# A fused perceiver layer on one core: another order within an attention step, on GpSimd and VectorE

## The chip, the core and the metric

One core of a Trainium2 chip runs the whole program. It has TensorE for matmuls and transposes (it writes only to the accumulator memory PSUM), VectorE, ScalarE, GpSimd (called Pool in the code and in the profile) and SyncE, whose queue issues nearly all DMAs. Each engine works through its own list of instructions in order, and the engines meet only at semaphores. The metric is the device time of one execution in microseconds; the median of three runs counts.

## The reference

For 128 batches of 32 tokens with width 128, three sublayers follow each other, each added to its input:

```
x = x + xattn(layernorm(x), ctx)      # linear attention over 257 context tokens, with its own layernorm
x = x + attn(layernorm(x))            # relative-position self attention
x = x + ffn(layernorm(x))             # 8 experts, best 2, and 2 shared ones

# attn, 16 heads of 8 columns
score = (einsum('bthd,bshd->bhts', q + u_bias, k) + rel_shift(einsum('bthd,phd->bhtp', q + v_bias, p))) / sqrt(8)
ctx   = einsum('bhts,bshd->bthd', softmax(score), v)
out   = ctx @ Wout.T + bout
```

## The kernel before

The 4096 tokens are 32 tiles of 128 rows; a tile is 4 batches of 32 tokens. All work is in software pipelines that are written out fully, and the order of each engine's instructions is the order in which the code names them. There are three stages. `cross` does the first sublayer and the projections for the second. `attend` does the self attention and starts at step `MERGE` = 33 of `cross`, whose last steps are interleaved with the first of `attend`. `feed` does the experts and starts when all 32 tiles of attention have been added to x.

`attend(i)` is one step. In it each engine works on several tiles of different age; `on(k)` means that tile i-k exists. This is what one tile passes through, with the step in which each part is issued:

- TensorE, step t: 32 small score matmuls (L984) into PSUM. They wait until the sum of the tile before has been read out.
- VectorE, step t: the scores plus the position scores (L756, the sum), and the maximum per head (L764).
- GpSimd, step t: scores minus maximum (L459).
- ScalarE, step t+1: the exponential (L567).
- TensorE, step t+2: four transposes of it (L1003); ScalarE, step t+2: their copy to SBUF (L562).
- GpSimd and ScalarE, step t+2: the value blocks. The 128x128 values of a tile are spread by four copies into a block buffer `v_blk` with two slots, heads 0 and 1 on GpSimd (L314) and heads 2 and 3 on ScalarE (L313). They wait until the slot's last user, the output matmuls of tile t-2, is done.
- TensorE, step t+3: 32 output matmuls (L1019). They wait for the copied transposes (step t+2 of ScalarE) and for all four value copies.
- VectorE, step t+4: reciprocal and normalization (L741, L746).
- TensorE, step t+5: a transpose (L996); ScalarE, step t+5: its copy (L557); TensorE, step t+6: the output projection (L1009).
- VectorE, step t+6: the addition to x (L761, the residual). The transpose L996 of the next step waits for it.

Until tile 31 is through, TensorE also makes the position scores (`positions`, L963) of one tile per step, and ScalarE stores them (`keep_positions`, L501). In the first 12 steps of `attend` this still runs (position tiles 20 to 31); after it, steps 12 to 31 have attention alone.

The order within a step before:

- TensorE: L984 (tile i), L996 (i-5), L1003 (i-2), L1009 (i-6), L1019 (i-3), L963.
- VectorE: L741, L746 (i-4), L756 (i), L761 (i-6), L764 (i).
- GpSimd: L459 (i), L314 twice (i-2).
- ScalarE: L313 twice (i-2), L557 (i-5), L562 (i-2), L567 (i-1), L501.

The wait of the output matmuls:

```
if on(3):
    pe.wait_ge(et_done, j - 2)
    pe.wait_ge(vblk_pool, 2 * (j - 2))
    pe.wait_ge(vblk_act, j - 2)
    pe.wait_ge(v_done, min(j + MERGE - 4, TILES))
    if on(4):
        pe.wait_ge(cn_done, j - 3)
```

Of the kernel before, what the change touches and what calls it, by code (L numbers as in the profile page):

```python
# [8 lines left out]
NB, S, D = 128, 32, 128  # L9
S2 = 257  # L10
ARENA = 11400
HEADS, HD = 16, 8
P = 128
# [7 lines left out]
KB = GROUPS - 1  # L21
POS_AT = 13
MERGE = TILES + 1
PR = 4
HG = P // S
POS = 2 * S - 1
# [38 lines left out]
def perceiver_kernel(nc, x, ctx_main, ctx_last, mask, weights, rows, out, pos_scratch, piece_scratch):  # L65
# [9 lines left out]
    with ctx:  # L75
# [216 lines left out]
        def cap(count):  # L292

            return min(count, TILES) if isinstance(count, int) else count
# [107 lines left out]
        @block.gpsimd  # L402
        def _(pool):
            pool.memset(calm[:], 0.0).then_inc(calm_set, 1)
            pool.memset(half[:], -0.5).then_inc(half_set, 1)
            pool.memset(clw[:], 0.0).then_inc(ones_set, 1)
            pool.memset(clm[:], 0.0).then_inc(ones_set, 1)
            pool.memset(c_sb[:, :, :, :, D:GW], 1.0).then_inc(ones_set, 1)
            pool.memset(cl_piece[:, 0:1, D:GW], 1.0).then_inc(last_ones_set, 1)
            pool.memset(cl_piece[:, 1:PIECES, D:GW], 0.0).then_inc(last_ones_set, 1)  # L410
            pool.memset(k_blk[:, 0], 0.0).then_inc(zeros_set, 1)
            pool.wait_ge(half_set, 1)

            def cross(i, slot, on):
                other = (slot + 1) % 2
                if on(5):
                    pool.wait_ge(yn_done, i - 4)
                    pool.tensor_tensor(fin[:, other, :], yn[:, other, :], ROW("ln_g"), ALU.mult).then_inc(fin_mul, 1)
                    pool.wait_ge(fin_mul, i - 4)
                    pool.tensor_tensor(fin2[:, other, :], fin[:, other, :], ROW("ln_b"), ALU.add).then_inc(fin_add, 1)  # L420
                    pool.wait_ge(fin_add, i - 4)
                    pool.tensor_tensor(at(x_all, i - 5), at(x_all, i - 5), fin2[:, other, :], ALU.add).then_inc(x_new, 1)
                if on(6):
                    pool.wait_ge(ve2_done, i - 5)
                    pool.tensor_tensor(rs2[:, slot:slot + 1], ve2[:, slot:slot + 1], half[:], ALU.pow).then_inc(rs2_done, 1)  # L425
                if on(0):
                    pool.wait_ge(ve1_done, i + 1)
                    pool.tensor_tensor(rs1[:, slot:slot + 1], ve1[:, slot:slot + 1], half[:], ALU.pow).then_inc(rs1_done, 1)
                if on(4):
                    pool.wait_ge(ven_done, i - 3)  # L430
                    pool.tensor_tensor(rsn[:, slot:slot + 1], ven[:, slot:slot + 1], half[:], ALU.pow).then_inc(rsn_done, 1)
                if is_step(i, 1):
                    pool.wait_ge(rows_in, 16)
                if on(1):
                    pool.wait_ge(x1_done, i)
                    pool.tensor_tensor(at(x1b, (i - 1) % 8), x1[:, other, :], ROW("xbo"), ALU.add).then_inc(x1b_done, 1)
                if on(7):
                    if is_step(i, 7):
                        pool.wait_ge(abo_set, 1)
                    pool.wait_ge(xn_done, i - 6)  # L440
                    pool.tensor_tensor(at(x_all, i - 7), at(x_all, i - 7), abo_row[:], ALU.add).then_inc(xb_done, 1)
                for g in range(1, KB):
                    if is_step(i, g):
                        pool.memset(k_blk[:, g], 0.0).then_inc(zeros_set, 1)
                if is_step(i, KB):
                    pool.memset(v_blk[:], 0.0).then_inc(zeros_set, 1)
                if is_step(i, KB + 1):
                    pool.wait_ge(zeros_set, KB + 1)
                    for s in range(2):
                        pool.tensor_copy(v_blk[:, s, :, :, 32:OW].rearrange("p b g o -> p (b g) o"),  # L450
                                         W("ones4").unsqueeze(1).broadcast_to([P, BT * HG, 4])).then_inc(zeros_set, 1)

            def attend(i, n, on):
                slot = n % 2
                if on(0):
                    pool.wait_ge(mx_done, i + 1)
                    if on(2):
                        pool.wait_ge(e_done, i - 1)
                    pool.tensor_tensor(z_sb[:, slot, :].rearrange("p (h j) -> p h j", h=HEADS), sc[:, slot, :].rearrange("p (h j) -> p h j", h=HEADS),  # L459
                                       mx[:, slot, :].unsqueeze(2).broadcast_to([P, HEADS, S]), ALU.subtract).then_inc(z_done, 1)  # L460
                if on(2):
                    if is_step(i, 2):
                        pool.wait_ge(zeros_set, KB + 3)
                    if on(4):
                        pool.wait_ge(o_ps, i - 3)
                    pool.wait_ge(v_done, i - 1)
                    spread_values(pool, 0, i - 2, slot).then_inc(vblk_pool, 1)
                    pool.wait_ge(z_done, cap(i + 1))
                    pool.wait_ge(vblk_pool, 2 * (i - 2) + 1)
                    spread_values(pool, 1, i - 2, slot).then_inc(vblk_pool, 1)  # L470
                    pool.wait_ge(vblk_pool, 2 * (i - 2) + 2)

            merged(cross, 7, attend, MERGE + 2, 2)

            def gate(i, slot, on):
                if on(0):
                    pool.wait_ge(ve3_done, i + 1)
                    pool.tensor_tensor(rs3[:, slot:slot + 1], ve3[:, slot:slot + 1], half[:], ALU.pow).then_inc(rs3_done, 1)  # L478
                if on(2):
                    pool.wait_ge(sg_done, i - 1)  # L480
                    pool.wait_ge(gates_done, i - 1)
                    pool.tensor_tensor(sgg[:, slot, :].rearrange("p (e n) -> p e n", e=EXPERTS), sg[:, slot, 0:FR].rearrange("p (e n) -> p e n", e=EXPERTS),  # L482
                                       gates[:, slot, :].unsqueeze(2).broadcast_to([P, EXPERTS, HID]), ALU.mult).then_inc(sgg_done, 1)

            pipeline(pool, gate, 2)

        @block.scalar
        def _(act):
# [13 lines left out]

            def cross(i, slot, on):

                if on(POS_AT + 1):
                    keep_positions(i - POS_AT - 1)
                if on(0):
                    act.wait_ge(xt_ps, i + 1)
# [31 lines left out]
            def attend(i, n, on):  # L540
# [3 lines left out]
                if on(2):  # L544
                    if on(4):
                        act.wait_ge(o_ps, i - 3)
                    act.wait_ge(v_done, i - 1)
                    if is_step(i, 2):
                        act.wait_ge(zeros_set, KB + 3)
                    for h in range(2, HG):  # L550
                        last = spread_values(act, h, i - 2, slot)
                    last.then_inc(vblk_act, 1)
                if on(5):
# [9 lines left out]
                if on(1):  # L563
                    act.wait_ge(z_done, i)
                    if on(3):
                        act.wait_ge(et_ps, i - 2)
                    act.activation(e_sb[:, other, :], z_sb[:, other, :], ACT.Exp, scale=1.0 / math.sqrt(HD)).then_inc(e_done, 1)  # L567

            merged(cross, POS_AT + 1, attend, MERGE, 5)
            act.activation(warm[:], half[:], ACT.Silu)  # L570
# [28 lines left out]
        def _(dve):  # L599
# [137 lines left out]
            def attend(i, n, on):  # L737
# [11 lines left out]
                if on(0):  # L749
                    dve.wait_ge(s_ps, i + 1)  # L750
                    u = i // UT
                    if i % UT == 0:
                        dve.wait_ge(pos_in[u % UPG], 16 * BT * (u // UPG + 1))
                    if on(2):
                        dve.wait_ge(z_done, i - 1)
                    dve.tensor_tensor(sc[:, slot, :].rearrange("p (g n) -> p g n", g=HG), s_ps_t,  # L756
                                      pos_sb[:, u % UPG, i % UT, :].rearrange("p (g n) -> p g n", g=HG), ALU.add).then_inc(sc_done, 1)
                if on(6):
                    dve.wait_ge(a_ps, i - 5)
                    dve.wait_ge(xb_done, i - 5)  # L760
                    dve.tensor_tensor(at(x_all, i - 6), a_ps_t, at(x_all, i - 6), ALU.add).then_inc(x_att, 1)  # L761
                if on(0):
                    dve.wait_ge(sc_done, i + 1)
                    dve.tensor_reduce(mx[:, slot, :], heads(sc[:, slot, :]), AX, ALU.max).then_inc(mx_done, 1)  # L764
            merged(cross, 9, attend, MERGE + 2, 6)

            def feed(i, slot, on):
# [71 lines left out]
        def _(pe):  # L839
# [127 lines left out]
            def attend(j, n, on):  # L967
# [41 lines left out]
                    mm(a_ps_t, cnt[:, slot, :], W("awo"), start=True, stop=True).then_inc(a_ps, 1)  # L1009
                if on(3):  # L1010
                    pe.wait_ge(et_done, j - 2)
                    pe.wait_ge(vblk_pool, 2 * (j - 2))
                    pe.wait_ge(vblk_act, j - 2)
                    pe.wait_ge(v_done, min(j + MERGE - 4, TILES))
                    if on(4):
# [122 lines left out]
```

## Time and profile before

| | |
|---|---|
| median of 3 runs | 468.46 us (467.53 to 471.03) |
| the profiled execution | 471.76 us, span 469.6 us |
| mean granted TensorE clock | 0.960 |
| busy share TensorE, VectorE, ScalarE, GpSimd | 93%, 75%, 48%, 50% |
| first and last score matmuls of attention start | 222.09 us, 318.19 us |
| last residual of attention | 330.81 us |

The span is the time from the first to the last instruction; 2.16 us of the profiled execution lie outside it. Times in the rows below are microseconds from the start of the span. In a row of the timeline stand the start, the duration, the engine, the line, the operation with what it writes and reads, the number of instructions merged into the row, and in brackets the idle time of the engine just before it and what ended it by the profile's inference. PEld is TensorE's weight load, which overlaps the matmuls.

### The profile page before, as it was taken

The page shows a single profiled execution, that of the slowest core. Times are in us where ns is not written, and L with a number is a line of the kernel's source. Part 1 is how long each engine was busy: PE and PEld are TensorE (multiplying, and loading weights), DVE is VectorE, ACT ScalarE, POOL GpSimd, SP SyncE. Part 2 cuts the span into 40 slices and gives each one's busy share as a digit, 9 for nine tenths or more (in the row PEclk, how much of TensorE's full clock was granted, in tenths as well). Part 3 has the DMA queues.
Part 4 walks back from the last instruction along what each step waited for, and adds up shares of the span by engine and source line. Part 5 has one row for each costly group of instructions (what it writes and reads, how often), then busy time and mean ns, then how long its engine had stood idle before and what let it go on. Part 6 is the DMA issues. An engine that isn't in the chain of part 4 may idle for free.

```text
span 469.6 us, 18886 instructions
## 1 busy us (share of the span) xinstructions
PE 435.0 (93%) x7202; PEld 339.9 (72%) x7202; DVE 353.0 (75%) x1457; ACT 227.2 (48%) x645; POOL 235.9 (50%) x433
## 2 busy tenths in 40 slices
PE   6999999999999999998698878787699999999996
PEld 6988999988888888885354556554377677777675
DVE  6877777776667766666555668875699999999994
ACT  1123444444455444553667868876344444444442
POOL 5756666665655556644535355664233433333331
PEclk8899999999999999997759989999799999999999
DMA  5786333355434678342236553300000000000000
GB/s 157 236 226 184 97 94 95 95 140 157 141 105 123 165 217 246 102 121 62 91 118 174 144 147 107 92 5 3 1 13 17 19 17 14 17 18 17 19 19 23
DMA packets 50409, 45.09 MB, mean 96 GB/s; under 512 B 3792, under 2 KB 42384, under 8 KB 50192
## 3 DMA queue, kind: packets, MB, share of 16 engines
q1 hardware_dynamic: 49920, 43.79, 32.4%
q8 instruction: 58, 0.95, 0.9%
q14 instruction: 31, 0.25, 0.2%
q10 hardware_dynamic: 400, 0.10, 0.1%
HBM read 31.19 MB, written 10.58 MB: 89 GB/s over the span
## 4 chain that ended last, share of the span: by engine, by line
PE 84%; ACT 6%; issue 5%; DVE 3%; POOL 1%; DMA 0%; ACTq 0%; DVEq 0%; POOLq 0%
PE psum L1059 8%; PE psum L862 7%; PE psum L863 6%; PE psum L932 6%; PE psum L1048 6%; PE psum L1049 6%; PE psum L963 4%; PE psum L1037 3%; PE psum L1045 3%; PE psum L928 3%; PE psum L943 3%; PE psum L912 3%; PE psum L1019 3%; PE psum L984 2%; PE psum L1003 2%
## 5 line engine op out<-in xcount | busy, mean ns | idle before, releaser
L478 POOL TENSOR_TENSOR arena<-arena,half 128x1 f32<-128x1 f32 x32 | 17.5, 548 | 83.6 <-DVE arena L826 83.6
L459 POOL TENSOR_TENSOR arena<-arena 128x512 f32<-128x512 f32 x32 | 33.5, 1047 | 43.6 <-DVE arena L764 43.6
L862 PE MATMUL psum<-arena 128*128 128x129 f32 x256 | 53.1, 289 | 0.0
L720 DVE SCALAR_TENSOR_TENSOR arena<-row_sb,arena,psum 128x128 f32<-128x128 f32 x128 | 36.6, 377 | 17.5 <-PE psum L932 17.4
L863 PE MATMUL psum<-arena 128*128 128x129 f32 x256 | 49.5, 274 | 0.0
L501 ACT ACTIVATE pos_st<-psum 128x512 f32<-128x512 f32 x32 | 19.1, 597 | 54.3 <-PE psum L963 54.2
L425 POOL TENSOR_TENSOR arena<-arena,half 128x1 f32<-128x1 f32 x32 | 17.5, 548 | 51.9 <-DVE arena L679 51.9
L1059 PE MATMUL psum<-w_sb,arena 128*128 128x128 f32 x320 | 41.1, 275 | 1.7 <-ACT arena L579 1.7
L862 PEld LDWEIGHTS psum<-arena 128*128 128x128 f32 x256 | 40.4, 198 | 1.0 <-DMA arena<-piece_scratch 0.2
L1059 PEld LDWEIGHTS psum<-w_sb,arena 128*128 128x128 f32 x320 | 38.4, 192 | 2.8 <-ACT arena L579 2.2
L863 PEld LDWEIGHTS psum<-arena 128*128 128x128 f32 x256 | 38.9, 192 | 0.0
L482 POOL TENSOR_TENSOR arena<-arena 128x512 f32<-128x512 f32 x32 | 33.3, 1042 | 5.4 <-DVE arena L834 5.4
L779 DVE TENSOR_SCALAR arena<-x_all,arena 128x128 f32<-128x128 f32 x32 | 30.5, 954 | 5.9 <-POOL arena L478 1.7
L932 PE MATMUL psum<-w_sb,arena 128*128 128x128 f32 x256 | 33.8, 275 | 0.0
L1048 PE MATMUL psum<-w_sb,arena 128*128 128x512 f32 x64 | 33.5, 605 | 0.0
L1049 PE MATMUL psum<-w_sb,arena 128*128 128x512 f32 x64 | 32.8, 593 | 0.0
L585 ACT ACTIVATE arena<-arena 128x1 f32<-128x1 f32 x32 | 6.5, 203 | 52.1 <-DVE arena L795 52.1
L932 PEld LDWEIGHTS psum<-w_sb,arena 128*128 128x128 f32 x256 | 31.2, 192 | 0.0
L756 DVE TENSOR_TENSOR arena<-psum,pos_sb 128x512 f32<-128x512 f32 x32 | 22.0, 689 | 10.4 <-PE psum L984 10.3
L705 DVE TENSOR_TENSOR arena<-psum,w_sb 128x128 f32<-128x128 f32 x32 | 9.3, 291 | 27.3 <-PE psum L921 27.3
L578 ACT ACTIVATE arena<-psum 128x512 f32<-128x512 f32 x32 | 19.1, 597 | 21.2 <-PE psum L1041 21.2
L864 PE MATMUL psum<-arena 128*128 128x129 bf16 x128 | 28.2, 220 | 0.0
(149 smaller groups left out, 1244.7 us busy)
## 6 DMA issues: line engine op xcount, KB each, us to landing
arena<-in_ctx_main SPq DMA_DIRECT2D x32, 512.0 KB
pos_scratch<-pos_st SPq DMA_DIRECT2D x32, 256.0 KB, 3.2
pos_sb<-pos_scratch SPq DMA_DIRECT2D x64, 128.0 KB, 2.9
k_blk<-k_all SPq DMA_DIRECT2D x64, 32.0 KB
out_x<-x_all SPq DMA_DIRECT2D x32, 64.0 KB, 1.5
pos_sb<-in_mask SPq DMA_DIRECT2D x1, 1028.0 KB, 5.1
arena<-piece_scratch SPq DMA_DIRECT2D x64, 9.1 KB
w_sb<-in_weights SPq DMA_DIRECT2D x1, 964.0 KB, 7.1
```

Source lines behind the costliest of these rows:

```text
L459: pool.tensor_tensor(z_sb[:, slot, :].rearrange("p (h j) -> p h j", h=HEADS), sc[:, slot, :].rearrange("p (h j) -> p h j", h=HEADS), mx[:, ...
L482: pool.tensor_tensor(sgg[:, slot, :].rearrange("p (e n) -> p e n", e=EXPERTS), sg[:, slot, 0:FR].rearrange("p (e n) -> p e n", e=EXPERTS), ...
L720: dve.scalar_tensor_tensor(t_sb[:, slot, b, :], ROW("xbv"), g_sb[:, slot, b, D:GW], t_bank[:, b * D:(b + 1) * D], ALU.mult, ALU.add).then_ ...
L756: dve.tensor_tensor(sc[:, slot, :].rearrange("p (g n) -> p g n", g=HG), s_ps_t, pos_sb[:, u % UPG, i % UT, :].rearrange("p (g n) -> p g n" ...
L779: dve.tensor_scalar(x3[:, other, :], at(x_all, i - 1), mv3[:, other, 0:1], rs3[:, other:other + 1], ALU.subtract, ALU.mult).then_inc(x3_do ...
L862: mm(o, c_sb[:, slot, b, 0, 0:D], c_sb[:, slot, b, 0, :], start=True, stop=False)
L863: mm(o, c_sb[:, slot, b, 1, 0:D], c_sb[:, slot, b, 1, :], start=False, stop=False)
L864: last = mm(o, clw[:, slot, b, 0:D], clm[:, slot, b, :], start=False, stop=True)
L932: last = mm(t_bank[:, b * D:(b + 1) * D], g_sb[:, slot, b, 0:D], W("xwv"), start=True, stop=True)
L1048: mm(bank[0][:, :], x3t[:, other, :], W("w1"), start=True, stop=True).then_inc(w1_ps, 1)
L1049: mm(bank[1 + 6 * other][:, :], x3t[:, other, :], W("w3"), start=True, stop=True).then_inc(w3_ps, 1)
L1059: last = mm(bank[5][:, 0:D], ht[:, other, c * P:(c + 1) * P], W("w2")[:, c * D:(c + 1) * D], start=(c == 0), stop=(c == CHUNKS - 1))
```

## The change

Within a step of `attend`, GpSimd now makes the value blocks of tile i-2 before the subtraction of tile i, and VectorE takes the maximum of tile i before the residual of tile i-6. On ScalarE `keep_positions` moves from the beginning of the next step of `cross` to the end of the step of `attend`. The number of heads that GpSimd copies gets a name, `POOL_HEADS`, and stays 2. Between its two value copies GpSimd waits for the subtractions of the earlier tiles, and in the first steps for its own earlier additions (`xb_done`).

```
 # GpSimd, attend
-                if on(0):
-                    pool.wait_ge(mx_done, i + 1)
-                    if on(2):
-                        pool.wait_ge(e_done, i - 1)
-                    pool.tensor_tensor(z_sb[...], sc[...], mx[...], ALU.subtract).then_inc(z_done, 1)
                 if on(2):
...
                     pool.wait_ge(v_done, i - 1)
                     spread_values(pool, 0, i - 2, slot).then_inc(vblk_pool, 1)
-                    pool.wait_ge(z_done, cap(i + 1))
-                    pool.wait_ge(vblk_pool, 2 * (i - 2) + 1)
-                    spread_values(pool, 1, i - 2, slot).then_inc(vblk_pool, 1)
-                    pool.wait_ge(vblk_pool, 2 * (i - 2) + 2)
+                    pool.wait_ge(z_done, min(i, TILES))
+                    if i <= 3:
+                        pool.wait_ge(xb_done, i + MERGE + 2 - 6)
+                    pool.wait_ge(vblk_pool, POOL_HEADS * (i - 2) + 1)
+                    for h in range(1, POOL_HEADS):
+                        spread_values(pool, h, i - 2, slot).then_inc(vblk_pool, 1)
+                    pool.wait_ge(vblk_pool, POOL_HEADS * (i - 1))
+                if on(0):
+                    pool.wait_ge(mx_done, i + 1)
+                    if on(2):
+                        pool.wait_ge(e_done, i - 1)
+                    pool.tensor_tensor(z_sb[...], sc[...], mx[...], ALU.subtract).then_inc(z_done, 1)
 # ScalarE, cross and attend
-                if on(POS_AT + 1):
+                if on(POS_AT + 1) and i <= MERGE:
                     keep_positions(i - POS_AT - 1)
...
                     act.activation(e_sb[:, other, :], z_sb[:, other, :], ACT.Exp, ...).then_inc(e_done, 1)
+                if i + MERGE - POS_AT < TILES:
+                    keep_positions(i + MERGE - POS_AT)
 # VectorE, attend, after the sum
+                if on(0):
+                    dve.wait_ge(sc_done, i + 1)
+                    dve.tensor_reduce(mx[:, slot, :], heads(sc[:, slot, :]), AX, ALU.max).then_inc(mx_done, 1)
                 if on(6):
                     dve.wait_ge(a_ps, i - 5)
                     dve.wait_ge(xb_done, i - 5)
                     dve.tensor_tensor(at(x_all, i - 6), a_ps_t, at(x_all, i - 6), ALU.add).then_inc(x_att, 1)
-                if on(0):
-                    dve.wait_ge(sc_done, i + 1)
-                    dve.tensor_reduce(mx[:, slot, :], heads(sc[:, slot, :]), AX, ALU.max).then_inc(mx_done, 1)
 # TensorE, attend
-                    pe.wait_ge(vblk_pool, 2 * (j - 2))
+                    pe.wait_ge(vblk_pool, POOL_HEADS * (j - 2))
```

## Rows read from the trace of the kernel before

**Rows 1.** Windows of two stretches of attention: with positions, and without.

```profile
249.30:267.30 18.00, 15.65 (x455) 8.81 (x451) 10.88 (x27) 13.26 (x31) 7.82 (x16) 1.00 0.57 149
267.30:320.50 53.20, 43.55 (x1428) 30.76 (x1420) 40.44 (x99) 42.39 (x101) 31.09 (x60) 0.97 0.30 84
```

The columns are the stretch, its length, the busy time and number of instructions of PE, PEld, DVE, ACT and POOL, the granted clock, the DMA share and GB/s.

**Rows 2.** Source view of L1019: what ended its idle time (us, times).

```profile
  ACT arena L562: 14.5, 28
```

**Rows 3.** Timeline, 298.8 to 303.8 us, two steps without positions.

```profile
298.81 0.49 PE L1009 MATMUL psum<-w_sb,arena 128*128 128x128 f32 x2
...
299.34 0.29 DVE L761 TENSOR_TENSOR x_all<-psum,x_all 128x128 f32<-128x128 f32 x1 [0.29 <-PE psum L1009]
...
299.55 0.68 DVE L764 TENSOR_REDUCE arena<-arena 128x16 f32<-128x512 f32 x1
...
300.36 1.05 POOL L459 TENSOR_TENSOR arena<-arena 128x512 f32<-128x512 f32 x1 [0.68 <-DVE arena L764]
...
301.35 0.69 POOL L314 COPY v_blk<-v_all 32x128 f32<-32x128 f32 x2
...
302.14 0.47 PE L1019 MATMUL psum<-v_blk,arena 128*32 128x36 f32 x32 [0.34 <-ACT arena L562]
...
302.54 0.51 PE L984 MATMUL psum<-k_blk,qu_all 32*32 32x128 f32 x32
...
302.99 0.33 PE L996 MATMUL psum<-w_sb,arena 128*128 128x128 f32 x1
...
303.15 0.60 PE L1003 MATMUL psum<-w_sb,arena 128*128 128x128 f32 x4
303.23 0.69 DVE L756 TENSOR_TENSOR arena<-psum,pos_sb 128x512 f32<-128x512 f32 x1
303.35 0.28 ACT L557 ACTIVATE arena<-psum 128x128 f32<-128x128 f32 x1
...
303.68 0.49 PE L1009 MATMUL psum<-w_sb,arena 128*128 128x128 f32 x2
303.79 0.60 ACT L562 ACTIVATE arena<-psum 128x512 f32<-128x512 f32 x1 [0.16 <-PE psum L1003]
```

**Rows 4.** Timeline, 293.8 to 294.9 us, a step after a hitch.

```profile
293.78 0.59 ACT L562 ACTIVATE arena<-psum 128x512 f32<-128x512 f32 x1
...
294.12 0.69 POOL L314 COPY v_blk<-v_all 32x128 f32<-32x128 f32 x2
...
294.88 0.38 PEld L1019 LDWEIGHTS psum<-v_blk,arena 128*32 128x32 f32 x32 [0.64 <-ACT arena L562]
```

**Rows 5.** Timeline, 309.6 to 311.8 us, one turn of ScalarE.

```profile
309.66 0.60 ACT L562 ACTIVATE arena<-psum 128x512 f32<-128x512 f32 x1 [0.16 <-PE psum L1003]
...
310.28 0.63 ACT L567 ACTIVATE arena<-arena 128x512 f32<-128x512 f32 x1
...
310.94 0.62 ACT L313 ACTIVATE v_blk<-v_all 32x128 f32<-32x128 f32 x2
...
311.58 0.28 ACT L557 ACTIVATE arena<-psum 128x128 f32<-128x128 f32 x1
311.76 0.59 ACT L562 ACTIVATE arena<-psum 128x512 f32<-128x512 f32 x1
```

**Rows 6.** Timeline, 254.1 to 255.3 us, a step with positions.

```profile
254.17 0.69 POOL L314 COPY v_blk<-v_all 32x128 f32<-32x128 f32 x2
...
254.82 0.49 PE L1009 MATMUL psum<-w_sb,arena 128*128 128x128 f32 x2 [0.23 <-ACT arena L557]
255.24 0.35 PEld L1019 LDWEIGHTS psum<-v_blk,arena 128*32 128x32 f32 x32
```

**Rows 7.** Timeline of PE, two hitches inside the score matmuls.

```profile
277.01 0.47 PE L984 MATMUL psum<-k_blk,qu_all 32*32 32x128 f32 x19 [1.62 <-issue]
...
308.51 0.41 PE L984 MATMUL psum<-k_blk,qu_all 32*32 32x128 f32 x6 [0.62 <-issue]
```

**Rows 8.** Timeline of PE, score matmuls after the longest hitch.

```profile
279.16 0.73 PE L984 MATMUL psum<-k_blk,qu_all 32*32 32x128 f32 x32
...
282.09 0.53 PE L984 MATMUL psum<-k_blk,qu_all 32*32 32x128 f32 x32
```

More of the change, by code:

```diff
@@ L23 @@
 MERGE = TILES + 1
+POOL_HEADS = 2
 PR = 4
@@ L454, in attend @@
                 slot = n % 2
-                if on(0):
-                    pool.wait_ge(mx_done, i + 1)
-                    if on(2):
-                        pool.wait_ge(e_done, i - 1)
-                    pool.tensor_tensor(z_sb[:, slot, :].rearrange("p (h j) -> p h j", h=HEADS), sc[:, slot, :].rearrange("p (h j) -> p h j", h=HEADS),
-                                       mx[:, slot, :].unsqueeze(2).broadcast_to([P, HEADS, S]), ALU.subtract).then_inc(z_done, 1)
                 if on(2):
@@ L467, in attend @@
                     spread_values(pool, 0, i - 2, slot).then_inc(vblk_pool, 1)
-                    pool.wait_ge(z_done, cap(i + 1))
-                    pool.wait_ge(vblk_pool, 2 * (i - 2) + 1)
-                    spread_values(pool, 1, i - 2, slot).then_inc(vblk_pool, 1)
-                    pool.wait_ge(vblk_pool, 2 * (i - 2) + 2)
+                    pool.wait_ge(z_done, min(i, TILES))
[9 more added lines that the diff above has]
+                        pool.wait_ge(e_done, i - 1)
+                    pool.tensor_tensor(z_sb[:, slot, :].rearrange("p (h j) -> p h j", h=HEADS), sc[:, slot, :].rearrange("p (h j) -> p h j", h=HEADS),
+                                       mx[:, slot, :].unsqueeze(2).broadcast_to([P, HEADS, S]), ALU.subtract).then_inc(z_done, 1)
             merged(cross, 7, attend, MERGE + 2, 2)
@@ L549, in attend @@
                         act.wait_ge(zeros_set, KB + 3)
-                    for h in range(2, HG):
+                    for h in range(POOL_HEADS, HG):
                         last = spread_values(act, h, i - 2, slot)
```

## The prediction, made before the changed kernel was run

> **What bounds the kernel now.** I read the windows first. Attention after the position scores are done, 267.30 to 320.50 us, holds 20 steps in 53.20 us [rows 1], 2.66 us each, and in it no engine is full: ScalarE is busy 42.39 / 20 = 2.12 us per step, VectorE 40.44 / 20 = 2.02, GpSimd 31.09 / 20 = 1.55. TensorE's 43.55 / 20 = 2.18 counts pipelined matmuls side by side. So a loop of waits sets the pace, and the next thing to read is what each engine waits for.
>
> The source view of the output matmuls L1019 says that ScalarE's copy L562 ended their idle time, 28 entries over matmuls and weight loads, 14.5 us [rows 2]. The code speaks against that name: the output matmuls of step j use tile j-3, whose transposes were copied one step earlier. What else do they wait for? GpSimd's value copies of tile j-3, issued by GpSimd in its step j-1, behind the subtraction of tile j-1. Where a hitch has pulled the two candidates apart the timeline decides. L562 ends at 293.78 + 0.59 = 294.37, L314 at 294.12 + 0.69 = 294.81, and the weight load starts at 294.88 [rows 4]: 0.51 us after the one, 0.07 us after the other. In the undisturbed pair of steps it is the same 0.1 us after L314 (301.35 + 0.69 = 302.04, matmul at 302.14) [rows 3]. So GpSimd is the releaser.
>
> That gives the loop, start to start [rows 3]: L1009 to the residual L761 0.53, to the maximum L764 0.21, to the subtraction L459 0.81, to the value copies L314 0.99, to L1019 0.79, to the scores L984 0.40, to the transpose L996 0.45, to ScalarE's copy L557 0.36, to L1009 0.33. The sum is 4.87 us, from 298.81 to 303.68, and it covers two steps, since L1019 of step j hangs on GpSimd's step j-1. An undisturbed step is thus 2.43 us. The other 0.23 us of the mean are hitches (1.62 and 0.62 us in [rows 7]) and the slower steps behind them.
>
> With position scores it is another loop: there L314 ends at 254.86, 0.38 us before the weight load of L1019 at 255.24, which comes 0.42 us behind L1009, and L1009 itself waited for ScalarE's L557 [rows 6]. GpSimd is not in it.
>
> **The change part by part.** No instruction of work is added or removed, none changes its size; only places move.
>
> *GpSimd's order.* The value copies of tile i-2 (0.69 us) come ahead of the subtraction of tile i. They need only the slot, free since the output matmuls of step i-1, and fill time in which GpSimd sat idle for the maximum (0.68 us before L459 [rows 3]). L1019 gets them a good step before it needs them; the loop above is cut at L459 to L314. What is late next? I rebuild the loops from the same rows. The longest goes through ScalarE: L557 to L1009 0.33 [rows 3], L1009 to L1019 0.42 with nothing between [rows 6], L1019 to L984 0.40, to L996 0.45, to L1003 0.16, to L562 0.64 [rows 3], to the exponential L567 0.62, to L313 0.66, to L557 0.64 [rows 5]. Sum 4.32, again over two steps, since the L562 reached is that of the next step: 2.16 us per step. ScalarE on its own, back to back, turns in 311.76 - 309.66 = 2.10 us [rows 5], VectorE in about the 2.02 us of its busy time. So the step falls from 2.43 to 2.16, by (4.87 - 4.32) / 2 = 0.275 us, and ScalarE is nearly full.
>
> The subtraction now stands behind the copies. Queued behind it on GpSimd is nothing but the next step; its reader, the exponential, is issued by ScalarE one step later. The copies end 0.69 us after their slot is free, about when the maximum arrives, so I cost this at nothing. If the cover were gone, the price would be at most 0.69 us on that path, of which a whole step (2.16) less the 1.05 of L459 is spare.
>
> *VectorE's order.* The maximum moves ahead of the residual, so it no longer waits for L1009: with the sum at 303.23 and lasting 0.69, it could begin at about 303.94 instead of behind the residual. Alone this edit would cut the same old loop at L1009 to L764. Together with the first it cuts what is already cut, so it adds nothing; the two are not summed. It has a cost: the residual comes after the maximum, at 303.94 + 0.68 = 304.62 and ends at 304.91, and the transpose L996 of the next step waits for it. In the new pace that is due at 302.99 + 2.16 = 305.15 [rows 3]. 0.24 us are spare, less a semaphore's way of about 0.1. Bounds of the edit: a loss of nothing to 0.1 us per step, and a gain of nothing. I take nothing.
>
> *The added waits.* Between its two copies GpSimd waits for subtractions up to tile i-1, done a step before, and for its own additions (`xb_done`) in steps 2 and 3. Both are behind it in its own queue order. Cost nothing; bounds zero and the 0.1 us that a semaphore takes, inside time in which GpSimd is idle.
>
> *ScalarE.* `keep_positions` of tile i+20 stood first in step i+34 of `cross`, directly behind `attend(i)`; now it stands last in `attend(i)`. Between the two places lies no instruction, so ScalarE's list is the same. The same holds for `POOL_HEADS` = 2. Cost nothing, no range.
>
> *Where it counts.* The 12 steps with positions run in the other loop and stay as they are, and so do `cross` and `feed`. The stretch without them has steps 12 to 31, and step 32 still makes output matmuls that wait for GpSimd: 20 turns. 20 x 0.275 = 5.5 us, less some 0.2 us since not every one of them ran in the pure loop (those behind the long hitch were held by TensorE's clock [rows 8]): 5.3 us. The profiled execution would come to 471.76 - 5.3 = 466.5 us, its span to 464.3. It lies 3.3 us over the median of the runs; the saving doesn't depend on that, so the median is 468.46 - 5.3 = 463.2 us.
>
> **A rule against the trace.** TensorE stops inside the score matmuls for 1.62 and 0.62 us with nothing to wait for [rows 7], which looks like code that hasn't arrived. The Trainium skill (Runtime: NRT & Kernel Launch, Instruction fetch mechanics) says that the fetch is sequential and hidden, because instructions are dispatched more slowly than they are brought in. By the rule a faster step would make no such hitches; the trace doesn't agree that there are none.
>
> **The rivals.**
> - *The change finds nothing to cut:* L562 really is the releaser, as the view has it. For it speaks [rows 2], against it [rows 4]. Then 0: 468.5 us. Chance 0.06.
> - *Code comes at its own pace.* If TensorE's instructions arrive at fixed times, steps that run faster only lengthen the next hitch. The last hitch ended at 308.51 [rows 7]; only the turns after it, about 6, keep their 0.275 us: 1.7 us, 466.8 us. For it: the hitches exist. Against it: in the 31 us between the two rows lie some 12 steps, nearly all without one, so supply isn't the pace in general. Chance 0.12.
> - *VectorE becomes the bound.* With the residual last, VectorE waits for L1009 at the end of each step with the next reciprocal, normalization and sum queued behind it. If it keeps the 0.29 us wait that it has now [rows 3] on top of its 2.02 us, plus the way of its own semaphores, a step takes 2.3 to 2.35: a gain of about 0.1 x 20 = 2.0 us, 466.5 us. Against it: the maximum's 0.68 us now lie ahead of the residual and cover that wait. Chance 0.12.
> - *Slower: TensorE's clock.* After the 1.62 us hitch TensorE ran at its lower level: the score matmuls took 0.73 us instead of 0.51, and a step 282.09 - 279.16 = 2.93 us [rows 8]. If the new rhythm left it at the 1.2 GHz level through the stretch, 20 steps would take 58.6 us instead of 53.2: +5.4, 473.9 us. It begins to cost more than the change gives when over about 7 of 20 steps run so (5.3 / (2.93 - 2.16)). Against it: TensorE waits less than before, and the stretch has a mean of 0.97 [rows 1]. Chance 0.04.
>
> **How the numbers follow.** My forecast, 2.16 us per step, has the remaining 0.66. Its own range is 461.4 to 464.4 us: down to a gain of 4.1 us if the residual's spare is used up in some steps, up to 7 us if the steps behind the hitches shorten too (2.93 us in [rows 8]). The rivals on the short side lie at 466.5 to 468.5. To leave out no more than 2 in 10 the range has to hold the two middle rivals: 461.2 to 467.0 us. A change within 1% (4.7 us) is about what a measurement of this kernel can't tell from none. Faster by over 1% means below 463.8: the larger part of the forecast's 0.66, 0.57. The rest of it and three rivals give 0.38 for within 1%. Slower by over 1% gets the clock's 0.04 and a hundredth for a mishap: 0.05.
>
> **What the changed profile would show.** Right, if in the stretch without positions the starts of L1019 alternate around 2.16 us, L314 starts about 0.5 us after the start of L1019 and before L459, L1019 follows L1009 by 0.42 us with no idle time named, ScalarE's four lines run nearly back to back, and the last residual moves from 330.8 to about 325.5, and if the scores of step 12 still start near 267.3, where the stretch without positions begins [rows 1]. Wrong, if the steps stay at 2.43 (the first rival), if the "issue" gaps inside L984 grow (the second), if L761 or L741 now holds up L996 or L756 (the third), or if the clock row of this stretch falls below 0.9 (the fourth). The number itself would be wrong also if the end of attention moves as forecast and the start of the experts, which waits on late weights and on nothing else of this, did not move with it.

## The result, and the profile after

Over 20 runs of each, before and after side by side, the changed kernel takes 467.43 us (465.69 to 470.46) and the kernel before 469.96 (467.53 to 474.43): ratio 0.9941, 95% interval 0.9922 to 0.9960. The change gives 2.8 us (1.9 to 3.7), about half of the 5.3 us that were forecast. The 467.43 us lie 0.4 above the stated range of 461.2 to 467.0; on the median of 468.46 that the forecast started from, the same saving would give 465.7 us instead of 463.2. The profiled execution took 466.37 us with a span of 464.4.

The two profiled executions differ by 5.2 us of span, and most of the surplus over 2.8 isn't the change. The first score matmul starts at 220.65 instead of 222.09 us, which is `cross`, untouched. From there to that of step 12 it is 43.93 instead of 45.23 us, with the granted clock between 235 and 250 us at 0.85 instead of 0.69. From the scores of step 12 to the last residual, where the change works, it is 60.61 (264.58 to 325.19) instead of 63.49 us (267.32 to 330.81): 2.88 us. `feed` is 0.4 us longer.

The windows of the two stretches that answer to [rows 1] (stretch, length, busy of PE, PEld, DVE, ACT, POOL, clock, DMA share, GB/s):

```profile
246.58:264.58 18.00, 15.88 (x485) 9.02 (x484) 11.76 (x28) 13.70 (x32) 8.74 (x16) 1.00 0.57 153
264.58:315.07 50.49, 43.26 (x1428) 29.88 (x1420) 40.50 (x98) 41.40 (x101) 30.22 (x60) 1.00 0.31 89
```

The same 1428 matmul records take 50.49 instead of 53.20 us, and no engine is busy for more than 43.26 of them. The source view of the output matmuls (now L1025) answers to [rows 2]: what ended their idle time is no longer ScalarE, and what is left has no releaser.

```profile
  issue: 3.5, 10
```

One loop of the changed kernel in the timeline. Its lines are L561 (was L557), L1015 (L1009), L1025 (L1019), L990 (L984), L1002 (L996), L1009 (L1003), L566 (L562), L571 (L567), L314 (ScalarE's value copies), and on GpSimd L315 (value copies) and L474 (subtraction).

```profile
281.09 0.28 ACT L561 ACTIVATE arena<-psum 128x128 f32<-128x128 f32 x1
...
281.42 0.49 PE L1015 MATMUL psum<-w_sb,arena 128*128 128x128 f32 x2 [0.29 <-ACT arena L561]
...
281.84 0.47 PE L1025 MATMUL psum<-v_blk,arena 128*32 128x36 f32 x32
...
282.23 0.52 PE L990 MATMUL psum<-k_blk,qu_all 32*32 32x128 f32 x32
...
282.69 0.33 PE L1002 MATMUL psum<-w_sb,arena 128*128 128x128 f32 x1
...
282.85 0.60 PE L1009 MATMUL psum<-w_sb,arena 128*128 128x128 f32 x4
...
283.16 0.69 POOL L315 COPY v_blk<-v_all 32x128 f32<-32x128 f32 x2
...
283.49 0.60 ACT L566 ACTIVATE arena<-psum 128x512 f32<-128x512 f32 x1
...
283.94 0.47 PE L1025 MATMUL psum<-v_blk,arena 128*32 128x36 f32 x32
...
284.11 0.63 ACT L571 ACTIVATE arena<-arena 128x512 f32<-128x512 f32 x1
...
284.33 0.49 PE L990 MATMUL psum<-k_blk,qu_all 32*32 32x128 f32 x29
284.47 1.05 POOL L474 TENSOR_TENSOR arena<-arena 128x512 f32<-128x512 f32 x1 [0.62 <-DVE arena L766]
...
284.77 0.62 ACT L314 ACTIVATE v_blk<-v_all 32x128 f32<-32x128 f32 x2
...
285.79 0.40 PE L990 MATMUL psum<-k_blk,qu_all 32*32 32x128 f32 x3 [0.97 <-issue]
```

From L561 to L314 the steps are 0.33, 0.42, 0.39, 0.46, 0.16, 0.64, 0.62, 0.66, the forecast's to 0.01 us. L1025 follows L1015 by 0.42 us with no idle time, and the L1025 shown here comes 2.10 us before the next. That is not the usual distance: of the 21 from 266.77 to 319.17 us three are 2.09 or 2.10 and nine 2.36 or 2.37. The last line is the new thing: after 29 of the 32 passes of the scores TensorE stops for 0.97 us, waiting for nothing. The profile has such stops all along (timeline of PE, those inside a group of L990 or L1025):

```profile
272.85 0.47 PE L990 MATMUL psum<-k_blk,qu_all 32*32 32x128 f32 x19 [0.92 <-issue]
...
277.73 0.27 PE L1025 MATMUL psum<-v_blk,arena 128*32 128x36 f32 x6 [0.55 <-issue]
...
290.78 0.48 PE L990 MATMUL psum<-k_blk,qu_all 32*32 32x128 f32 x22 [0.35 <-issue]
...
295.51 0.28 PE L1025 MATMUL psum<-v_blk,arena 128*32 128x36 f32 x9 [0.45 <-issue]
...
303.72 0.41 PE L990 MATMUL psum<-k_blk,qu_all 32*32 32x128 f32 x6 [0.96 <-issue]
...
312.91 0.32 PE L1025 MATMUL psum<-v_blk,arena 128*32 128x36 f32 x12 [0.18 <-issue]
```

What to see: the splits. The stops of [rows 7] had 19 and 6 passes behind them; here stand the same 19 and 6, and new ones between. A step has 71 passes (32 of the scores, 1, 4, 2, and 32 of the output matmuls; the trace shows each of the 16 fp32 matmuls of a group as two). Counted out, from the 19 behind 272.85 to the 6 behind 277.73 lie 19 + 39 in one step and 65 in the next, 123 passes; to 285.79 another 248, then 123, 123, 248 and 246. They all lie at multiples of 123 to 124 passes. That is 1111 passes from 272.85 to 312.91 in 40.06 us: 4.47 us per 124. In the kernel before, from 277.01 to 308.51 [rows 7], it is 865 passes in 31.50 us: 4.52. The forecast step of 2.16 us would want 124 passes in 3.77 us, and the old one of 2.43 already wanted them in 4.24. So both kernels stood at the same pace of about 4.5 us per 124 passes. One entry doesn't fit the count: 0.18 us at 307.01 in the kernel before, in front of L1019. Whether code that comes at its own pace or the waits set the time is what the experiments had to tell apart.

### The profile page after: what moved, and what is told of

The parts are those of the page before. It is cut to its first block, busy times and chain, and to the rows that moved or that the text cites. A ratio compares the mean times of both kernels' runs of the same rounds, so it can differ in the third digit from the quotient of the medians.

```text
span 464.4 us, 18885 instructions
## 1 busy us (share of the span) xinstructions
PE 430.2 (93%) x7202; PEld 334.6 (72%) x7202; DVE 353.6 (76%) x1457; ACT 226.6 (49%) x645; POOL 235.9 (51%) x433
## 4 chain that ended last, share of the span: by engine, by line
PE 80%; issue 6%; ACT 6%; DVE 4%; DMA 2%; POOL 1%; SPq 0%; ACTq 0%; DVEq 0%; POOLq 0%
PE psum L1065 8%; PE psum L868 6%; PE psum L1054 6%; PE psum L1055 6%; PE psum L938 6%; PE psum L869 6%; PE psum L969 4%; PE psum L1043 4%; PE psum L1051 3%; PE psum L934 3%; PE psum L949 3%; PE psum L918 3%; PE psum L1015 2%; ACT v_blk L314 2%; PE psum L990 2%
## 5 line engine op out<-in xcount | busy, mean ns | idle before, releaser
L474 POOL TENSOR_TENSOR arena<-arena 128x512 f32<-128x512 f32 x32 | 33.5, 1048 | 39.0 <-DVE arena L766 39.0
L870 PE MATMUL psum<-arena 128*128 128x129 bf16 x128 | 28.2, 220 | 0.0
```

What stands on the lines that cost most here:

```text
L870: last = mm(o, clw[:, slot, b, 0:D], clm[:, slot, b, :], start=False, stop=True)
```

## The experiments

Twelve runs were made: ten new kernels, one of them twice, and the changed kernel again. "Pace" below is the time per 124 passes between the stops, counted as above.

**One part alone.** First GpSimd's part on the kernel before, then VectorE's. The waits, which move with each part, are left out of these cuts of the code.

```
# pool_only, GpSimd
-                if on(0):
-                    pool.tensor_tensor(z_sb[...], sc[...], mx[...], ALU.subtract).then_inc(z_done, 1)
                 if on(2):
                     spread_values(pool, 0, i - 2, slot).then_inc(vblk_pool, 1)
...
                     spread_values(pool, 1, i - 2, slot).then_inc(vblk_pool, 1)
+                if on(0):
+                    pool.tensor_tensor(z_sb[...], sc[...], mx[...], ALU.subtract).then_inc(z_done, 1)
# dve_only, VectorE
+                if on(0):
+                    dve.tensor_reduce(mx[:, slot, :], heads(sc[:, slot, :]), AX, ALU.max).then_inc(mx_done, 1)
                 if on(6):
                     dve.tensor_tensor(at(x_all, i - 6), a_ps_t, at(x_all, i - 6), ALU.add).then_inc(x_att, 1)
-                if on(0):
-                    dve.tensor_reduce(mx[:, slot, :], heads(sc[:, slot, :]), AX, ALU.max).then_inc(mx_done, 1)
```

> The kernel before with GpSimd's order alone changed. If the value copies were what held the output matmuls, this part carries the whole gain: an undisturbed step falls from 2.43 to 2.16 us, and the ratio to the kernel before is within 0.002 of the whole change's 0.994. If VectorE's part carries it, the ratio is 1.000.

> The kernel before with VectorE's order alone changed. The loop of waits runs through both places (projection to residual to maximum to subtraction to value copies), so opening it at the maximum should give nearly the same: an undisturbed step of about 2.20 us, ratio 0.994 to 0.996. If the two parts added up, each would give about half, 0.997. If the loop was misread and the maximum is not in it: 1.000.

Measured: 0.9934 (0.9908 to 0.9961) and 0.9933 (0.9904 to 0.9963). Each part alone gives all that both give. By itself that would also be so if the two opened different loops and something else capped the gain at 2.8 us. That both open the loop of the prediction is shown by the wait: the idle time of the output matmuls that the view puts down to L562, 14.5 us before [rows 2], is gone in the first kernel and 1.0 us in the second. The stops sit behind the same passes again, with a pace of 4.43 and 4.44 us. This doesn't yet say why the gain is 2.8 and not 5.3.

**Fewer passes of TensorE.** Half the score matmuls left out in the steps 12 to 31, first in the changed kernel, then in both.

```
-                    for b in range(BT):
+                    for b in range(BT if j < 12 else 2):
                         for h in range(HG):
...
                             last = mm(s_ps_t[...], qu_all[...], k_blk[...], start=True, stop=True)
```

> The changed kernel, with the score matmuls of batches 2 and 3 of a tile left out in the steps 12 to 31 (16 instead of 32, so those scores are wrong). Theory of the code supply: TensorE's gaps sit at a fixed count of its instructions, 124 matmuls with their weight loads apart, and a step now has 55 matmuls instead of 71; the gaps move in time, still lie 124 matmuls apart and shrink to under 1 us in sum (4.4 us in the changed kernel), so the time falls by over 4 us. Theory that the gaps are disturbances at certain times (DMA traffic): their sum stays about 4 us and the time falls only by the shorter loop, 20 x 0.11 = 2.2 us.

Measured: 0.9788 (0.9728 to 0.9847), 7 us below the changed kernel's 0.9941, with four runs and so some 3 us of uncertainty. The last stop, 0.27 us, ends at 265.84, 0.8 us before the scores of step 12; in the stretch without positions there is none. Both points are the code supply's.

> The kernel before with the same 16 score matmuls per tile left out in steps 12 to 31. If the change lost its gain to the code supply, then here, where TensorE has 55 matmuls a step and hardly any gap in either order, the two orders differ by the full 20 x (2.43 - 2.15) = 5.6 us: the old order with half the scores runs 5 to 6 us slower than the new order with half the scores. If my count of the loop was too high, they differ by the 2.8 us that the whole change gave.

> The changed kernel with half the scores in steps 12 to 31 again, on the same chip as the old order with half the scores, for the difference of the two. Code supply: ratio to the kernel before near 0.979, against about 0.990 for the old order. Loop overcounted: 0.979 against 0.985.

Measured on one chip: old order 0.9871 (0.9846 to 0.9896), new order 0.9767 (0.9732 to 0.9802). The difference is 0.0104 of 472.7 us, 4.9 us; the two intervals combined make it about 2.9 to 6.9, so the 2.8 us of an overcounted loop lie just outside. The timelines of PE, output matmuls only, first the old order, then the new one:

```profile
291.79 0.56 PE L1019 MATMUL psum<-v_blk,arena 128*32 128x36 f32 x32 [0.37 <-ACT arena L562]
...
294.27 0.47 PE L1019 MATMUL psum<-v_blk,arena 128*32 128x36 f32 x32 [0.39 <-ACT arena L562]
```

```profile
291.95 0.47 PE L1025 MATMUL psum<-v_blk,arena 128*32 128x36 f32 x32
...
294.10 0.47 PE L1025 MATMUL psum<-v_blk,arena 128*32 128x36 f32 x32
...
296.20 0.47 PE L1025 MATMUL psum<-v_blk,arena 128*32 128x36 f32 x32
```

In the old order L1019 still has idle time in front of it in each step (that the view puts it down to L562 is the misnaming of [rows 2]), in the new one none. Each has one stop left in the stretch (0.20 us at 280.57, 0.67 us at 277.33). After it, with 55 passes a step, both orders run free: 2.36 to 2.48 us a step over 13 steps in the old order, 2.09 to 2.16 over the last 14 in the new one. Two steps of the new one take 4.25 us, where the prediction's loop, with 32 passes of the scores, had 4.32. So the loops of the prediction were right, and with the supply out of the way the change is worth about its forecast. Half the passes shorten TensorE's way less than the expectations had it (0.11 us in each step): from L990 to L1002 it is 0.38 instead of 0.46 us, and the loop meets it once in two steps.

**Are the stops other traffic?** The position loads of tiles 20 to 31 left out, and VectorE's wait for them lowered to match.

```
-            for u in range(2 * UPG + 2, UNITS):
-                sp.wait_ge(sc_done, UT * (u - UPG + 1))
-                load_positions(u)
```

> The changed kernel without the loads of the position scores for the tiles 20 to 31 (their sums use what earlier tiles left, so those tiles are wrong). Half of the stretch without positions then has no DMA traffic but code. If the gaps of TensorE come from position loads in the way of its code, their sum falls from 4.4 us to under 2 and the time by 2 to 3 us. If the code comes at its own pace whatever else runs, the gaps and the time stay within 1 us.

Measured: 0.991 (0.9877 to 0.9943), overlapping the changed kernel. Timeline of PE, four of its stops:

```profile
274.48 0.47 PE L987 MATMUL psum<-k_blk,qu_all 32*32 32x128 f32 x19 [1.20 <-issue]
...
287.69 0.40 PE L987 MATMUL psum<-k_blk,qu_all 32*32 32x128 f32 x3 [0.97 <-issue]
...
305.47 0.41 PE L987 MATMUL psum<-k_blk,qu_all 32*32 32x128 f32 x6 [0.96 <-issue]
...
315.22 0.32 PE L1022 MATMUL psum<-v_blk,arena 128*32 128x36 f32 x12 [0.73 <-issue]
```

The same passes, a pace of 40.74 us for 1111, 4.55 us per 124. Without the loads the stops are no smaller, so contention with them isn't the cause.

**A longer loop, a shorter loop.** If the waits set the time, ScalarE's length must show; if the supply does, it must not.

```
# act_pause, behind the exponential
+                if 12 <= i < TILES:
+                    act.activation(pause[:, i:i + 1], half[:], ACT.Exp)
# pool3
-POOL_HEADS = 2
+POOL_HEADS = 3
```

> The changed kernel with one more 128x1 operation of about 0.2 us on ScalarE behind each exponential of steps 12 to 31. ScalarE's own turn grows from 2.10 to 2.30 us, so the undisturbed step grows from 2.16 to 2.30, 20 x 0.14 = 2.8 us, if the waits alone set the time. If the code supply sets it, TensorE's gaps shrink by as much and the time grows by under 1.5 us.

> The changed kernel with three of the four value copies on GpSimd. By the waits ScalarE's part of the loop gets 0.31 us shorter: in the steps with positions 3.19 to 2.88 (12 x 0.31 = 3.7 us), without them 2.16 to about 2.05 (20 x 0.11 = 2.2 us), ratio to the kernel before 0.981. If the code supply limits both stretches (87 passes a step are 3.09 us, 71 passes are 2.52), only about 1.2 us come, 0.991, and TensorE's gaps grow.

> The changed kernel itself, on the same chip as the next three, as their yardstick: ratio to the kernel before 0.994.

Measured: the pause 0.9919 (0.9893 to 0.9945), no slower by this than the changed kernel's 0.9941 and 0.9926, which ran on other chips; 2.8 us more would be about 0.999. Its stops didn't shrink as I had expected: 5.6 us in sum in attention against 4.85, at a pace of 4.53. In the one profiled execution the time from the scores of step 12 to the last residual is 62.97 us, against 60.61 and 61.31 in the two of the changed kernel, so this run alone would prove little. Three heads on GpSimd 0.9918 (0.9883 to 0.9954), the changed kernel beside it 0.9926 (0.9894 to 0.9958): no difference, where the waits promised 5.9 us. The timeline of PE with three heads:

```profile
282.10 0.47 PE L1025 MATMUL psum<-v_blk,arena 128*32 128x36 f32 x32
...
284.15 0.47 PE L1025 MATMUL psum<-v_blk,arena 128*32 128x36 f32 x32
...
288.00 0.40 PE L990 MATMUL psum<-k_blk,qu_all 32*32 32x128 f32 x3 [0.97 <-issue]
...
292.95 0.48 PE L990 MATMUL psum<-k_blk,qu_all 32*32 32x128 f32 x22 [0.63 <-issue]
...
297.91 0.28 PE L1025 MATMUL psum<-v_blk,arena 128*32 128x36 f32 x9 [1.00 <-issue]
...
302.30 0.45 PE L1025 MATMUL psum<-v_blk,arena 128*32 128x36 f32 x28 [0.32 <-issue]
...
306.07 0.41 PE L990 MATMUL psum<-k_blk,qu_all 32*32 32x128 f32 x6 [0.96 <-issue]
```

The free step is 2.05 us, as worked out, and with positions 2.91. But in the stretch without positions a stop stands now at every multiple of 124 passes but one, together with those before it 9.6 us in attention against 4.85 in the changed kernel, and the pace is 4.60. What the loop gained, the stops took.

**More passes.** The output matmuls of one batch issued twice.

```
-                        for b in range(BT):
+                        for b in ((0, 0, 1, 2, 3) if j >= 12 else range(BT)):
                             last = mm(o_ps_t[...], et[...], v_blk[...], start=True, stop=True)
```

> The changed kernel with the four output matmuls of batch 0 issued twice in steps 12 to 34 (each is two passes in the trace, so 79 instead of 71 matmul passes a step; the result is the same). By their own time they lengthen TensorE's way by about 0.1 us, which the loop meets once in two steps: about 1.1 us in all. If code arrives at 4.4 us per 124 passes, a step needs 79 / 124 x 4.4 = 2.80 us instead of 2.52: 5 to 6 us more than the changed kernel, ratio to the kernel before 1.005.

Measured: 0.9993 (0.9969 to 1.0016), 3.2 us over the changed kernel on the same chip, with an uncertainty of nearly 2. That is more than the 1.1 us of the passes' own time and less than the forecast 5 to 6. In the profiled executions the time from the scores of step 12 to the last residual is 66.05 us against 61.31 in the changed kernel beside it, 4.7 us. The stops are at new places in the step and still a fixed count apart:

```profile
296.69 0.46 PE L1025 MATMUL psum<-v_blk,arena 128*32 128x36 f32 x23 [0.71 <-issue]
...
300.71 0.42 PE L990 MATMUL psum<-k_blk,qu_all 32*32 32x128 f32 x9 [0.95 <-issue]
...
305.47 0.32 PE L1025 MATMUL psum<-v_blk,arena 128*32 128x36 f32 x12 [0.35 <-issue]
```

From 23 left of 40 to 9 left of 32 in the step after next there are 23 + 79 + 23 = 125 passes, then 9 + 7 + 79 + 28 = 123, in 8.78 us: 4.39 per 124.

**ScalarE's value copies elsewhere.** Behind the exponential (act_late), and between the transposes' copy and the exponential (act_mid). The waits that move with them are left out.

```
# both: the value copies leave the head of the step
-                if on(2):
-                    for h in range(POOL_HEADS, HG):
-                        last = spread_values(act, h, i - 2, slot)
-                    last.then_inc(vblk_act, 1)
...
# act_mid: they stand here
+                if on(2):
+                    for h in range(POOL_HEADS, HG):
+                        last = spread_values(act, h, i - 2, slot)
+                    last.then_inc(vblk_act, 1)
                 if on(1):
                     act.activation(e_sb[:, other, :], z_sb[:, other, :], ACT.Exp, ...).then_inc(e_done, 1)
# act_late: they stand here
+                if on(2):
+                    for h in range(POOL_HEADS, HG):
+                        last = spread_values(act, h, i - 2, slot)
+                    last.then_inc(vblk_act, 1)
                 if i + MERGE - POS_AT < TILES:
                     keep_positions(i + MERGE - POS_AT)
```

> The changed kernel with ScalarE's two value copies moved behind the exponential of the step. In the 12 steps with positions they leave the loop position scores, store, value copies, transpose copy, projection, output matmuls, and the step falls from 3.19 us to ScalarE's own turn of about 2.75: 12 x 0.4 = 5 us, ratio to the kernel before 0.984. In the steps without positions the cyclic order is the same: nothing. If the code supply limits the steps with positions too (87 matmuls a step at 4.4 to 4.5 us per 124 matmuls is 3.1 us), nearly nothing is gained: 0.993.

> The changed kernel with ScalarE's two value copies between the copy of the transposes and the exponential, so that the store of the position scores no longer waits behind them. By the waits a step with positions falls from 3.19 to 2.8 us: 4.7 us, ratio to the kernel before 0.984. If the code supply limits that stretch, it falls to 3.09 at best: 1.2 us, ratio 0.991, and gaps appear in TensorE's list there.

Measured: 0.9935 (0.9909 to 0.9961) and 1.0011 (0.9982 to 1.0040). The first tells nothing of the supply: its steps with positions took 3.33 instead of 3.19 us, since the next transposes wait for the position store, which now stood behind the copies. The second I had misread more badly. Its timeline of PE:

```profile
290.49 0.66 PE L1009 MATMUL psum<-w_sb,arena 128*128 128x128 f32 x4 [0.66 <-ACT arena L571]
...
291.30 0.47 PE L1025 MATMUL psum<-v_blk,arena 128*32 128x36 f32 x32
...
293.14 0.66 PE L1009 MATMUL psum<-w_sb,arena 128*128 128x128 f32 x4 [0.59 <-ACT arena L571]
...
293.95 0.47 PE L1025 MATMUL psum<-v_blk,arena 128*32 128x36 f32 x32
```

Transposes, their copy, value copies, exponential, next transposes: 2.65 us around a loop of one step, which I hadn't drawn. It is slower, and tells by accident what the others don't: at 2.65 us a step, 124 passes take 4.62 us, just above the pace of the supply, and behind the stop at 278.85 there is only one more, of 0.28 us.

**The code in the traces.** The profile lists DMA packets of a kind "instruction". On its queue q8 they have 16,384 bytes each, and their number goes with TensorE's instructions: 58 in the kernels with all passes, 55 with half the scores, 59 with more passes. These are the lines of the DMA view for the passes between two stops, first 277.01 to 308.51 us of the kernel before (865 passes), then 272.85 to 312.91 us of the changed one (1111 passes); in them stand packets, MB and the share of 16 engines.

```profile
q8 instruction: 7, 0.11, 1.5%
```

```profile
q8 instruction: 9, 0.15, 1.5%
```

That is one packet per 123 to 124 passes in both. Here is each stop of the changed kernel beside the packet that landed last before it ended (us):

| stop ends | length | packet | from its landing to the end of the stop |
|---|---|---|---|
| 272.85 | 0.92 | 270.11 to 271.61 | 1.24 |
| 277.73 | 0.55 | 275.33 to 276.28 | 1.45 |
| 285.79 | 0.97 | 283.49 to 284.36 | 1.43 |
| 290.78 | 0.35 | 288.02 to 289.37 | 1.41 |
| 295.51 | 0.45 | 293.02 to 294.04 | 1.47 |
| 303.72 | 0.96 | 301.07 to 302.44 | 1.28 |
| 312.91 | 0.18 | 310.74 to 311.68 | 1.23 |

The same holds in all fourteen traces: of the 93 stops of attention all but the one at 307.01 end 1.1 to 1.6 us after such a packet has landed. Where a multiple of 123 to 124 passes has no stop, in the ten traces with the usual 71 passes a step, TensorE goes past it 1.2 to 2.9 us after the landing. So the stops are TensorE waiting for its code. The packet of a block never started before TensorE had begun the block before: in the same ten traces, over nine blocks each, it started 0.7 to 3.2 us behind the first pass of that block, 1.9 in the mean. With 1.15 us for the packet and 1.5 from landing to first pass this makes the 4.5 us of a block.

No kernel that computes the whole reference beat the changed one: 0.9918, 0.9919, 0.9933 and 0.9934 can't be told from its 0.9941 and 0.9926.

## Why the prediction was half right

*The releaser and the old loop: right.* The value copies on GpSimd, not ScalarE's copy, held the output matmuls. Either of the two cuts removes the wait or all but 1.0 us of it, and neither moved ScalarE's copy, so the view's own releaser [rows 2] was wrong. With half the scores the old order ran at 2.42 us a step, against the 2.43 of the loop.

*The new loop of 4.32 us and that the two parts don't add: right.* Its pieces came out to 0.01 us in the changed kernel, but it runs free there only between two stops. Where the supply allows, with half the scores, two steps take 4.25 us. The two single parts give 0.993 each.

*The steps with positions and ScalarE's list: right.* 3.19 us in both kernels.

*Twenty turns at 0.275 us: wrong, and this is the step that failed.* I took 2.43 us as what a step costs and put the other 0.23 us of the mean down to hitches that stay as they are. They don't: the mean of 2.66 was already near the supply's, 71 / 124 of 4.5 us is 2.58, and a faster loop can't go under that. The nine blocks of code behind the first stop, 1111 passes or 15.6 steps, were to get 15.6 x 0.275 = 4.3 us shorter; they took 40.94 us before (277.01 to 317.95) and 40.06 after, 0.9 less. The rest of the 2.88 us lies at the two ends. From the scores of step 12 to the end of the first stop it is 9.69 us before (267.32 to 277.01) and 8.27 after (264.58 to 272.85), 1.4 us. Of these 1.25 are in the one block ahead of that stop, whose packet started 4.08 us behind the first pass of the block before it in the old kernel and 2.49 in the new. With one trace of the kernel before, it isn't shown whether the change or chance made that packet late. From the end of the nine blocks to the last residual it is 12.86 and 12.28 us, 0.6.

*The rival of the code's own pace: this is what happened.* I gave it 0.12 and 1.7 us; the runs show 2.8. Its cause was right and its price was not: it kept the gain of the turns behind the last hitch alone. I argued against it from the wrong observation, that most steps run with no hitch. The passes would have told. The kernel before has a third stop:

```profile
290.55 0.40 PE L984 MATMUL psum<-k_blk,qu_all 32*32 32x128 f32 x3 [0.38 <-issue]
```

From the first of [rows 7] to it are 371 passes, from it to the second 494, three and four times 124.

*VectorE as the bound: no.* The transposes L1002 waited for the residual 0.9 us in all, two times (0.43 us at 315.61, 0.48 us at 322.98); the tight spare of 0.24 us was used up there. *The clock: no.* The stretch had 1.00, against 0.97 before.

The sentence of the Trainium skill (Runtime: NRT & Kernel Launch, Instruction fetch mechanics) is half borne out. It says that code comes in blocks of 256 instructions, and 123 to 124 passes with a weight load each and the waits between are about that. It also says that the fetch is hidden behind dispatch, and that fails here: where the loop asks for a block in 4.24 us or less, TensorE runs dry.

What stays open is what holds back the start of a packet by 0.7 to 3.2 us, and what the 1.1 to 1.6 us behind its landing are. The position loads aren't the cause. Fewer passes for the same result weren't tried, for instance output matmuls in bf16; the bf16 matmuls of `cross` (L870) have one pass each in the trace.

## What to carry to other kernels

Where a wait names an engine, look for a step in which the candidates were apart, and check in the code which tile is meant; then draw every loop, those of one step too, and add it up start to start. Before pricing a shorter loop, count the instructions between the unexplained stops of the fastest engine: if the count is the same each time, look in the DMA list for packets of the kind "instruction" that land ahead of each stop. If they are there, the spacing of the stops is a floor, and here only fewer instructions per step went under it. Of two reorderings that open the same loop one is enough.

## What the runs showed of the hardware

TensorE's small matmuls outran what brings their code. In ten kernels, with loops of different order and length, the stops came at multiples of 123 to 125 passes, and a block of so many took 4.4 to 4.6 us, with and without 24 loads of 128 KB beside them. A loop that asked for 124 passes in 4.62 us had one short stop once it ran evenly; those that asked for 4.24, 3.77 and 3.58 us all ended at 4.4 to 4.6. Each block came as one packet of 16,384 bytes that took 0.9 to 1.6 us there, and its first pass stood at least 1.1 us behind the landing. Half the passes in a group of scores shortened the way to the next group little (0.38 us for 16, 0.46 for 32).
